# A four-stage transformer stack on one core: a new opening (loads on two queues in order of use, idle products on TensorE), a clip moved to GpSimd, and a new order of all steps

## The chip, the cores and the metric

The kernel runs on one core of one Trainium2 chip. The core has five engines that run side by side: TensorE (PE, matrix products; PEld is its loading of weights), VectorE (DVE), ScalarE (ACT), GpSimd (POOL) and SyncE (SP, which here only issues transfers). Each engine takes its instructions strictly in the order in which the program lists them, and waits on semaphores for the others. The metric is the device time of one execution in microseconds (us), lower is better. Before the change the median of 3 runs is 530.44 us (526.6 to 531.73).

## What is computed

The input is `x` of 16 batches x 128 tokens x 128 features, and a context of 16 x 77 x 128. Each of four stages adds its output to `x`, and each begins with a layer norm:

```python
x = x + _L0_xattn_ref(_layernorm(x), ctx, ctx, ...)   # search for delays
x = x + _L0_ffn_ref(_layernorm(x), ...)               # two layers: local attention and gated feed-forward
x = x + _L1_xattn_ref(_layernorm(x), ctx, ...)        # cross attention both ways, gated mix
x = x + _L1_ffn_ref(_layernorm(x), ...)               # feed-forward with quantised weights and tokens
```

The first stage correlates tokens and context over all shifts, takes the 9 largest of the 128 correlations of a batch, and adds the context, shifted by these delays and weighted, to `x`. The second stage is by far the largest. Each of its two layers projects the tokens to queries, keys and values (8 heads of 64), divides queries and keys by their norm, `t / clip(norm, 1e-12)`, turns them by position (rotary), takes a masked softmax over blocks of 64 keys and the block before, and projects back; a feed-forward follows. All products are in float32, apart from the mask and the quantised last product (bfloat16).

## The kernel before, in words

The 16 batches go in four groups `g` of four batches. A table `ORDER` of 975 words sets the order of everything: a word such as `pq.0.3` names a step (here the query projection), a group and further numbers, and each engine walks the table and issues what it has to do for each word. The table so decides what stands behind what on each engine. Results of TensorE go to 8 PSUM banks; which step gets which bank also follows from the table (`bank_uses`).

The steps that matter here are, for group `g`:

- the search (first stage): `sst` moments of the tokens (DVE, then a power on POOL), `sxn` normalise (DVE), `sct` and `stx` transform context and tokens (PE lines 1407 and 1416, a copy on ACT), `spk` and `spq` project the spectra (PE: a one-row product, line 1425, and four products, line 1430; then DVE), `sco` the correlation and the search for the largest (PE line 1439, a chain of small operations on DVE), `sdw` the delay weights (DVE, then a store to DRAM on SP), `hank` loads them back as a matrix (SP), `vprime` the projected context (PE line 1485), `agg` applies the delays (PE line 1485) and then adds `x` and takes moments (DVE), with the powers on POOL;
- the preparation of weights: `wvo`, `b1` (24 one-column products, PE line 1459), `w1g`, `tables`, `small` (DVE), `magnitudes`, `rounding`; `loads` issues a second set of transfers on SP;
- the attention step `i` (layer and batch): `norm` (DVE) and `yT` (PE turns the tokens, ACT copies), `pq`, `pk`, `pv` (PE line 1476; ACT squares the first two), `ss` (DVE line 1017 sums squares and line 1022 clips them at 1e-24; POOL line 743 raises them to the power -1/2), `rot` (three operations on DVE, lines 1036, 1039 and 1044, then a product by the inverse norm on POOL, line 754), `tq`, `tk` (PE turns them, line 1468), `scores`, `sm` (DVE maximum, ACT exponentials), `nm` (DVE reciprocal, POOL product line 764), `pT`, `o`, `wo`;
- the feed-forward of the second stage (`hs xn hT gu down`) and the last two stages (`z_moments` to `ffn`).

For group 0 the chain search, `agg`, `norm`, `yT` must end before the first projection `pq.0.0` can start; the weights of the first layer must have been loaded for it. In the table of before, most of the search of group 1 and the preparation of weights stand ahead of `pq.0.0`. All loads of the opening are issued by SP in one queue.

## Time and profile before

| what | value |
| --- | --- |
| median of 3 runs | 530.44 us |
| the profiled execution's own time | 531.11 us |
| its span, first to last instruction | 529.3 us (1.8 us lie around it) |
| PE busy | 484.5 us (92%) |
| DVE busy | 457.6 us (86%) |
| ACT busy | 382.8 us (72%) |
| POOL busy | 281.0 us (53%) |
| mean granted TensorE clock | 0.976 |

The profile shows one execution. Its views are: the page (busy time of each engine, and the span in 40 slices, a digit being tenths of a slice), windows (busy time in chosen stretches), the timeline (instructions in order of time, neighbours of one kind merged, with the idle time ahead of them and what ended it in brackets), groups of instructions by line and shape, and the table of transfers. A float32 product shows as two PE records. Matmuls overlap, so a record lasts longer than its distance to the next one.

### The profile page before, as it was taken

How to read it: one execution, taken by the hardware profiler on the slowest of the kernel's cores; microseconds unless marked ns; L12 is line 12 of the kernel's file. 1: busy time of each engine (PE TensorE's matmuls, PEld its weight loads, DVE VectorE, ACT ScalarE, POOL GpSimd, SP SyncE). 2: the span in 40 equal slices, each digit the busy share in tenths (PEclk: the TensorE clock that was granted, in tenths of full speed). 3: DMA queues.
4: the chain of work that ended last, by engine and by line, in shares of the span. 5: the costliest groups of instructions: out<-in, count | busy, mean ns of one | idle time of the engine just before them, and what ended most of it. 6: DMA issues, size and time to landing. Idle time of an engine off the chain costs nothing.

```text
span 529.3 us, 10674 instructions
## 1 busy us (share of the span) xinstructions
PE 484.5 (92%) x3470; PEld 361.0 (68%) x3470; DVE 457.6 (86%) x1317; ACT 382.8 (72%) x1076; POOL 281.0 (53%) x255
## 2 busy tenths in 40 slices
PE   5879799999999999999999999999999999987754
PEld 4556457676768677777777778778767778965543
DVE  1457979999999988998998998899999988799886
ACT  1002378778777979897887799997977999749442
POOL 2001868666877788596669542667465663120100
PEclk9999799999999999999999999999999999999975
DMA  7361100000000000000000000000000000000000
GB/s 253 147 168 32 32 2 2 2 12 2 13 21 2 1 1 1 3 25 1 2 1 1 2 2 1 13 2 3 19 2 1 14 1 2 21 1 1 21 1 20
DMA packets 10881, 11.28 MB, mean 21 GB/s; under 512 B 535, under 2 KB 9931, under 8 KB 10700
## 3 DMA queue, kind: packets, MB, share of 16 engines
q1 hardware_dynamic: 10828, 10.61, 6.4%
q8 instruction: 29, 0.48, 0.4%
q14 instruction: 24, 0.20, 0.1%
HBM read 9.54 MB, written 1.06 MB: 20 GB/s over the span
## 4 chain that ended last, share of the span: by engine, by line
PE 58%; DVE 26%; ACT 8%; issue 4%; POOL 2%; DMA 1%; SPq 0%; DVEq 0%; ACTq 0%
PE bank L1476 19%; PE bank L1468 10%; PE bank L1485 7%; PE bank L1593 4%; PE bank L1560 4%; PE bank L1542 4%; PE bank L1430 2%; ACT prob L1292 2%; PE bank L1425 2%; DVE ssq L1017 2%; DVE nmax L1050 2%; DVE t_cos L1036 2%; DVE t_sin L1039 1%; DVE hconv L1201 1%; DVE gel L1092 1%
## 5 line engine op out<-in xcount | busy, mean ns | idle before, releaser
L743 POOL TENSOR_TENSOR rnorm<-ssqc,minus_half 128x8 f32<-128x8 f32 x64 | 104.8, 1643 | 37.0 <-DVE ssqc L1022 36.9
L1292 ACT ACTIVATE prob<-bank,nmax 128x128 f32<-128x128 f32 x256 | 91.0, 385 | 13.5 <-DVE nmax L1050 13.3
L1476 PE MATMUL bank<-late_weights,yT 128*128 128x512 f32 x192 | 99.6, 615 | 0.1
L754 POOL TENSOR_TENSOR qk<-t_cos,rnorm 128x512 f32<-128x512 f32 x64 | 67.0, 1049 | 53.3 <-issue 29.5
L764 POOL TENSOR_TENSOR prob<-prob,rinv 128x512 f32<-128x512 f32 x64 | 67.7, 1063 | 32.9 <-DVE rinv L1058 32.8
L1292 ACT ACTIVATION_READ_ACCUMULATOR prob<-bank,nmax 128x1 f32 x256 | 57.7, 226 | 0.0
L1050 DVE TENSOR_REDUCE nmax<-bank 128x4 f32<-128x512 f32 x64 | 43.2, 681 | 6.1 <-PE bank L1542 6.0
L1277 ACT ACTIVATE sq<-bank 128x512 f32<-128x512 f32 x64 | 39.4, 623 | 12.2 <-PE bank L1476 11.3
L1044 DVE TENSOR_TENSOR t_cos<-t_cos,t_sin 128x512 f32<-128x512 f32 x64 | 45.9, 716 | 2.2
L1593 PE MATMUL bank<-zT,w1g 128*128 128x256 f32 (+1 forms) x192 | 46.0, 380 | 0.0
L1017 DVE TENSOR_REDUCE ssq<-sq 128x8 f32<-128x512 f32 x64 | 43.2, 675 | 1.7 <-ACT sq L1277 1.5
L1036 DVE TENSOR_TENSOR t_cos<-bank,rope 128x512 f32<-128x512 f32 x64 | 43.5, 679 | 0.0
L1039 DVE TENSOR_TENSOR t_sin<-bank,rope 128x512 f32<-128x512 f32 x64 | 43.5, 679 | 0.0
L1468 PE MATMUL bank<-cst,qk 128*128 128x128 f32 x256 | 39.1, 279 | 3.8 <-POOL qk L754 3.5
L1468 PEld LDWEIGHTS bank<-cst,qk 128*128 128x128 f32 x256 | 30.6, 143 | 17.2 <-issue 10.5
L1255 ACT ACTIVATE probT<-bank 128x512 f32<-128x512 f32 x64 | 38.9, 628 | 4.2 <-PE bank L1468 4.0
L1476 PEld LDWEIGHTS bank<-late_weights,yT 128*128 128x128 f32 x192 | 31.2, 194 | 13.0 <-issue 11.1
L1593 PEld LDWEIGHTS bank<-zT,w1g 128*128 128x128 f32 (+1 forms) x192 | 32.9, 178 | 9.4 <-issue 3.5
L1468 PE MATMUL bank<-cst,prob 128*128 128x128 f32 x256 | 37.7, 275 | 0.6 <-POOL prob L764 0.3
L1468 PEld LDWEIGHTS bank<-cst,prob 128*128 128x128 f32 x256 | 29.7, 140 | 11.1 <-issue 8.3
L1542 PE MATMUL bank<-kT,qT 64*128 64x128 f32 x512 | 37.2, 285 | 0.0
L1542 PEld LDWEIGHTS bank<-kT,qT 64*128 64x128 f32 x512 | 31.1, 187 | 7.5 <-issue 7.5
(199 smaller groups left out, 1092.1 us busy)
## 6 DMA issues: line engine op xcount, KB each, us to landing
late_weights<-in_weights_dram SPq DMA_DIRECT2D x1, 2176.0 KB, 13.1
x<-in_x_dram SPq DMA_DIRECT2D x4, 256.0 KB, 2.7
...
```

The source lines that it names most:

```text
L743: rnorm_ready.raised_by(pool.tensor_tensor(rnorm[:, p, heads], ssqc[:, p, heads], minus_half[:, 0:HEADS], ALU.pow))
L754: qk_ready.raised_by(pool.tensor_tensor(qk[:, p, part, :].rearrange("p (h d) -> p h d", h=HEADS), t_cos[:, p, part, :].rearrange("p (h d) ...
L764: prob_ready.raised_by(pool.tensor_tensor(prob[:, p, s, :, :], prob[:, p, s, :, :], rinv[:, p, HALF * s:HALF * s + HALF].unsqueeze(2).to_b ...
L1017: steps.link(dve, dve.tensor_reduce(ssq[:, p, heads], sq[:, p, part, :].rearrange("p (h d) -> p h d", h=HEADS), AX.X, ALU.add))
L1036: dve.tensor_tensor(t_cos[:, p, part, :].rearrange("p (h d) -> p h d", d=DH), u[:, :].rearrange("p (h d) -> p h d", d=DH), cos, ALU.mult)
L1039: ins = dve.tensor_tensor(t_sin[:, p, part, :].rearrange("p (h c d) -> p h c d", c=2, d=DH // 2), u[:, :].rearrange("p (h c d) -> p h c d" ...
L1050: nmax_ready.raised_by(dve.tensor_reduce(nmax[:, ATTN_AT[(g, i)] % 2, HALF * s:HALF * s + HALF], banks.of(g, ("sim", i, s))[:, :].rearrang ...
L1292: ins = act.activation(prob[:, p, s, h, :], banks.of(g, ("sim", i, s))[:, h * 128:h * 128 + 128], ACT.Exp, bias=nmax[:, p, HALF * s + h:HA ...
L1468: ins = pe.transpose(u[0:rows, n * width:(n + 1) * width], part, (ident if idn is None else idn)[0:width, 0:width])
L1476: ins = pe.matmul(bk.of(g, name)[0:rows, 0:cols], lhsT, rhs, start=(n == 0), stop=(n == len(pairs) - 1))
L1542: ins = pe.matmul(banks.of(g, name)[:, h * 128:h * 128 + 128], qT[64 * s:64 * s + 64, p, h, :], kT[64 * s:64 * s + 64, p, h, :], start=Fal ...
L1593: ins = pe.matmul(banks.of(g, name)[0:HT[j], 256 * n:256 * n + 256], w1g[:, l, at:at + HT[j]], tokens, start=True, stop=True)
```

## The change

- **Loads.** SP no longer issues the constants, the first context, the tables and the scales; ACT issues these four ahead of its other work, on its own queue. SP issues tokens, one row of weights, early weights, transposed context, biases and the first layer's projection weights. The other layer weights and the feed-forward weights go to the step `loads`, which in the new table stands behind `hank.0`.
- **Idle products.** A new step `warm` issues two bfloat16 products of 128x128 by 128x512 on a zeroed operand into a free bank; nobody reads it. The table holds 25 such steps (50 products): 6 ahead of the first transform, 2 behind `sco.0`, 13 behind `vprime.0`, 3 behind `agg.0`, 1 behind `yT.0.0.0`. POOL zeroes the operand first (one memset of 128x512 bfloat16).
- **Clip.** In `ss` the clip goes from DVE (line 1022) to POOL (line 743 of the changed kernel), as a step that POOL waits for before the power; DVE hands over after the sum. There are 64 of them.
- **Order.** The whole table is new.

```diff
 ORDER = """
-    sct.0 sst.0 stx.0 sxn.0 spk.0 wvo.0 spq.0 sco.0 sdw.0 b1.0 w1g.0 tables.0 loads.0 small.0 hank.0 sct.1 vprime.0
+    warm.0.0 warm.0.1 warm.0.2 warm.0.3 warm.0.4 warm.0.5 sst.0 sct.0 sxn.0 wvo.0 spk.0 stx.0 spq.0 sco.0 warm.0.6
 ...
-            load(cst[:, 0:table_at], consts[:, 0:table_at], c_loaded)
-            load(ctx_all[:, 0:NB, :], ctx_in[0:NB].rearrange("b t d -> t b d"), f_ctx_loaded[0])
-            load(cst[:, table_at:], consts[:, table_at:], t_loaded)
-            load(scales[:, :, :, :].rearrange("p a l d -> p (a l d)"), row("scales")[0].partition_broadcast(128),
-            load(w1g[:, :, :].rearrange("p l f -> p (l f)"), packed("w1"), w1_loaded)
-            load(late[:, 3 * INNER:], weights[:, first + 3 * INNER:], rest_loaded)
             def other_loads(g):
                 load(later, x[NB:].rearrange("b t d -> t b d"), later_loaded)
+                load(late[:, 3 * INNER:], weights[:, first + 3 * INNER:], rest_loaded)
+                load(w1g[:, :, :].rearrange("p l f -> p (l f)"), packed("w1"), w1_loaded)
 ...
+            pool.memset(silb[:, 0, :], 0.0).then_inc(warm_set, 1)
 ...
+                rsteps.link(pool, pool.tensor_scalar(ssqc[:, p, heads], ssq[:, p, heads], 1e-24, None, ALU.max))
                 rnorm_ready.raised_by(pool.tensor_tensor(rnorm[:, p, heads], ssqc[:, p, heads],
 ...
-                steps.link(dve, dve.tensor_reduce(
-                    ssq[:, p, heads], sq[:, p, part, :].rearrange("p (h d) -> p h d", h=HEADS), AX.X, ALU.add))
                 if attn_step(g, i, 2):
                     before, j = attn_step(g, i, 2)
                     rnorm_ready.wait(dve, before, 2 * j + part + 1)
-                ssq_ready.raised_by(dve.tensor_scalar(ssqc[:, p, heads], ssq[:, p, heads], 1e-24, None, ALU.max))
+                ssq_ready.raised_by(dve.tensor_reduce(
+                    ssq[:, p, heads], sq[:, p, part, :].rearrange("p (h d) -> p h d", h=HEADS), AX.X, ALU.add))
 ...
+            def load(dst, src, loaded):
+                act.dma_start(dst, src).then_inc(loaded, 16)
+            load(ctx_all[:, 0:NB, :], ctx_in[0:NB].rearrange("b t d -> t b d"), f_ctx_loaded[0])
+            load(cst[:, 0:table_at], consts[:, 0:table_at], c_loaded)
+            load(cst[:, table_at:], consts[:, table_at:], t_loaded)
 ...
+            def keep_busy(g, n):
+                name = ("warm", n)
+                banks.wait_for(pe, g, name)
+                if n == 0:
+                    pe.wait_ge(warm_set, 1)
+                u = banks.of(g, name)
+                banks.fills(g, name, pe.matmul(u[:, :], silb[:, 0, 0:128], silb[:, 0, :], start=True, stop=True))
+                banks.frees(g, name, pe.matmul(u[:, :], silb[:, 0, 0:128], silb[:, 0, :], start=True, stop=True))
```

What the new table does to the queues shows in the order of instructions. On PE, before, this is what stands just ahead of the first projection (`L1476` with `late_weights,yT`); the rows with `cross` (`sct`), `attn` (`stx`), `corr_rows` and `gated` (`spk`, `spq`) and `spec` (`sco`) are all of group 1:

```order
L1407 MATMUL bank<-cst,cross 128x128 x4
L1485 MATMUL bank<-wvo,ctxT 77x128 x4
L1425 MATMUL bank<-corr_rows 128x512
L1430 MATMUL bank<-early_weights,gated 128x128 x4
L1485 MATMUL bank<-vprime,hank 128x128 x4
L1416 MATMUL bank<-cst,attn 128x128 x4
L1425 MATMUL bank<-corr_rows 128x512
L1430 MATMUL bank<-early_weights,gated 128x128 x4
L1468 MATMUL bank<-cst,y 128x128 x2
L1485 MATMUL bank<-wvo,ctxT 77x128 x4
L1439 MATMUL bank<-cst,spec 4x128
L1476 MATMUL bank<-late_weights,yT 128x512
```

And this is PE around the first projection in the changed kernel (the lines have moved by 10; `silb` is the idle product's operand):

```order
L1478 MATMUL bank<-cst,y 128x128 x2
L1709 MATMUL bank<-silb 128x512
L1710 MATMUL bank<-silb 128x512
L1495 MATMUL bank<-wvo,ctxT 77x128 x4
L1486 MATMUL bank<-late_weights,yT 128x512
L1478 MATMUL bank<-cst,y 128x128 x2
L1486 MATMUL bank<-late_weights,yT 128x512 x2
L1417 MATMUL bank<-cst,cross 128x128 x4
L1435 MATMUL bank<-corr_rows 128x512
L1440 MATMUL bank<-early_weights,gated 128x128 x4
L1486 MATMUL bank<-late_weights,yT 128x512
L1478 MATMUL bank<-cst,qk 128x128 x4
```

The search of group 1 (apart from `vprime.1`) now stands behind the first projection, mixed with the next ones; so do the 24 one-column products of `b1`.

On POOL, before, the first powers (`rnorm`) and the first products of the rotary (`qk`) stand like this, behind the two searches:

```order
L729 TENSOR_TENSOR search_rstd<-search_vareps,minus_half 128x4 x2
L734 TENSOR_TENSOR rstd<-vareps,minus_half 128x2 x2
L743 TENSOR_TENSOR rnorm<-ssqc,minus_half 128x8 x4
L754 TENSOR_TENSOR qk<-t_cos,rnorm 128x512 x2
L734 TENSOR_TENSOR rstd<-vareps,minus_half 128x2 x2
```

The same place on POOL in the changed kernel, where `ssqc<-ssq` is the clip:

```order
L734 TENSOR_TENSOR rstd<-vareps,minus_half 128x2 x2
L729 TENSOR_TENSOR search_rstd<-search_vareps,minus_half 128x4
L743 TENSOR_SCALAR ssqc<-ssq 128x8
L744 TENSOR_TENSOR rnorm<-ssqc,minus_half 128x8
L755 TENSOR_TENSOR qk<-t_cos,rnorm 128x512
```

The first product of the rotary no longer has four powers ahead of it but one clip and one power.

On SP, before, these transfers stand between the first layer's weights (`late_weights` 128x1536) and the load of the delay matrix (`hank`):

```order
L628 DMA late_weights<-in_weights_dram 128x1536
L628 DMA w1g<-in_weights_dram 128x1364
L628 DMA late_weights<-in_weights_dram 128x4352
L643 DMA delay_weights<-delay_w 4x256
L628 DMA cross<-in_ctx_dram 77x12x128
L628 DMA attn<-in_x_dram 128x12x128
L628 DMA gated<-in_weights_dram 128x512 x2
L656 DMA ctxF<-in_ctxT_dram 128x308
L652 DMA hank<-delay_weights 77x4x128
```

The same place on SP in the changed kernel:

```order
L631 DMA late_weights<-in_weights_dram 128x1536
L646 DMA delay_weights<-delay_w 4x256
L655 DMA hank<-delay_weights 77x4x128
L659 DMA ctxT<-in_ctxT_dram 128x308
L631 DMA cross<-in_ctx_dram 77x12x128
L631 DMA attn<-in_x_dram 128x12x128
L631 DMA late_weights<-in_weights_dram 128x4352
L631 DMA w1g<-in_weights_dram 128x1364
```

The load of the delay matrix has moved ahead of the second set of loads, and 2.9 MB of weights behind it.

## Rows read from the trace of the kernel before

**Rows 1.** Windows from:to, length; PE, PEld, DVE, ACT, POOL busy (instructions); clock; DMA share, GB/s.

```profile
0.00:49.40 49.40, 36.33 (x130) 27.20 (x130) 21.84 (x94) 4.83 (x8) 5.50 (x13) 1.00 0.49 158
49.40:92.80 43.40, 39.07 (x248) 24.32 (x247) 39.13 (x106) 28.35 (x85) 31.15 (x26) 0.92 0.06 15
...
130.00:410.00 280.00, 278.52 (x2127) 207.63 (x2125) 260.16 (x688) 235.44 (x688) 189.18 (x165) 1.00 0.02 6
...
480.00:529.30 49.30, 29.20 (x181) 21.66 (x179) 40.46 (x129) 25.12 (x52) 2.92 (x4) 0.81 0.04 11
```

**Rows 2.** Timeline: start, us, engine, line, names, shape, count [idle ahead]; first projection.

```profile
42.76 2.07 PE L1425 MATMUL bank<-corr_rows 1*128 1x512 f32 x2
44.76 2.08 PE L1430 MATMUL bank<-early_weights,gated 128*128 128x128 f32 x8
...
49.42 1.37 PE L1476 MATMUL bank<-late_weights,yT 128*128 128x512 f32 x2
```

**Rows 3.** Timeline of PE: the context transforms of two groups, early and later.

```profile
5.70 2.05 PE L1407 MATMUL bank<-cst,cross 77*128 77x128 f32 x8 [5.70 <-DMA cross<-in_ctx_dram]
...
54.28 1.06 PE L1407 MATMUL bank<-cst,cross 77*128 77x128 f32 x8
```

**Rows 4.** Windows, one stretch of the fill; columns as in rows 1.

```profile
61.10:67.00 5.90, 5.81 (x16) 2.81 (x16) 5.08 (x14) 2.18 (x4) 3.89 (x6) 0.50 0.15 44
```

**Rows 5.** Timeline: projections, first powers, first turned queries and the wait before them.

```profile
50.85 3.60 PE L1476 MATMUL bank<-late_weights,yT 128*128 128x512 f32 x8
...
53.69 6.44 POOL L743 TENSOR_TENSOR rnorm<-ssqc,minus_half 128x8 f32<-128x8 f32 x4 [9.57 <-DVE ssqc L1022]
...
61.19 1.12 PE L1468 MATMUL bank<-cst,qk 128*128 128x128 f32 x4 [3.38 <-POOL qk L754]
```

**Rows 6.** Timeline: two of POOL's memsets at the start.

```profile
1.36 0.11 POOL L718 MEMSET minus_half<- 128x16 f32 x1 [0.92 <-POOLq L1729]
...
2.01 0.52 POOL L721 MEMSET gel<- 128x512 f32 x1
```

**Rows 7.** Timeline of PE near the end: bfloat16 and float32 products of one shape.

```profile
519.58 0.61 PE L1468 MATMUL bank<-ident_b,silb 128*128 128x128 bf16 x4 [0.68 <-DVE silb L1212]
519.98 1.06 PE L1468 MATMUL bank<-cst,hconv 128*128 128x128 f32 x4
```

**Rows 8.** Timeline: the search of group 0 on DVE, and the products of `b1`.

```profile
6.25 1.12 DVE L833 TENSOR_SCALAR attn<-x,search_moments,search_rstd 128x128 f32<-128x128 f32 x4 [1.21 <-POOL search_rstd L729]
...
19.29 0.69 DVE L847 TENSOR_TENSOR gated<-bank,gated 128x512 f32<-128x512 f32 x1 [3.60 <-PE bank L1430]
...
21.27 4.72 PE L1459 MATMUL bank<-early_weights,w1g 128*128 128x1 f32 x24
21.38 0.28 DVE L856 COPY corr<-bank 4x128 f32<-4x128 f32 x1 [0.68 <-PE bank L1439]
...
24.24 0.34 DVE L876 TENSOR_SCALAR delay_w<-corr_e,corr_s 4x256 f32<-4x256 f32 x1
```

**Rows 9.** Timeline: group 1's delay weights, from the store to the product that reads them.

```profile
52.84 0.28 SPq L643 DMA_DIRECT2D delay_weights<-delay_w  x1
...
56.65 1.16 PE L1485 MATMUL bank<-vprime,hank 78*128 78x128 f32 x8 [0.46 <-DMA hank<-delay_weights]
```

**Rows 10.** Timeline: group 0 from `agg` to the turned tokens.

```profile
40.55 0.42 DVE L995 TENSOR_TENSOR x<-bank,x 128x256 f32<-128x256 f32 x1
...
43.23 0.60 DVE L975 TENSOR_SCALAR y<-x,meanvar,rstd 128x128 f32<-128x128 f32 x2
...
47.30 0.38 ACT L1264 ACTIVATE yT<-bank 64x256 f32<-64x256 f32 x1 [3.84 <-PE bank L1468]
```

**Rows 11.** Groups by line and shape: busy us, mean ns | idle ahead, and what ended it.

```profile
L743 POOL TENSOR_TENSOR rnorm<-ssqc,minus_half 128x8 f32<-128x8 f32 x64 | 104.8, 1643 | 37.0 <-DVE ssqc L1022 36.9
...
L1022 DVE TENSOR_SCALAR ssqc<-ssq 128x8 f32<-128x8 f32 x64 | 15.9, 249 | 2.2
...
L734 POOL TENSOR_TENSOR hrstd<-hvareps,minus_half 128x2 f32<-128x2 f32 x16 | 11.3, 706 | 6.3 <-DVE hvareps L968 5.6
```

More of the change, by code:

```diff
@@ L149 @@
 INPUT_SLOTS = 3
-PARTS = {"attn": "norm yT pq pk pv ss rot tq tk scores sm nm pT o wo", "ff": "hs xn hT gu down", "pre": "sst sxn sct stx spk spq sco sdw hank loads wvo tables b1 w1g small vprime agg rounding",
+PARTS = {"attn": "norm yT pq pk pv ss rot tq tk scores sm nm pT o wo", "ff": "hs xn hT gu down", "pre": "sst sxn sct stx spk spq sco sdw hank loads wvo tables b1 w1g small vprime agg rounding warm",
          "fin": "z_moments zn zT qc ks vs qs kc vc s1 s2 p1 p2 p1T c2s a s2c g mix mixT quant dT hc h hq hqT ffn"}
@@ new lines @@
+    warm.0.7 sdw.0 hank.0 vprime.0 warm.0.8 warm.0.9 warm.0.10 warm.0.11 warm.0.12 warm.0.13 warm.0.14 warm.0.15
+    warm.0.16 warm.0.17 warm.0.18 warm.0.19 warm.0.20 small.0 tables.0 loads.0 agg.0 norm.0.0 warm.0.21 warm.0.22
+    warm.0.23 norm.0.1 yT.0.0.0 warm.0.24 vprime.1 sst.1 ss.0.0.0 pq.0.0 yT.0.0.1 rot.0.0.0 pq.0.1 sxn.1 pk.0.0
+    ss.0.0.1 sct.1 rot.0.0.1 ss.0.1.0 spk.1 rot.0.1.0 pq.0.2 tq.0.0 ss.0.1.1 stx.1 pk.0.1 pq.0.3 pk.0.2 ss.0.2.0
+    rot.0.1.1 tk.0.0 rot.0.2.0 ss.0.2.1 spq.1 tq.0.1 scores.0.0 tk.0.1 sm.0.0.0 sco.1 sdw.1 pv.0.0 scores.0.1 pv.0.1
@@ new lines @@
+    sm.0.0.1 pk.0.3 rot.0.2.1 nm.0.0.0 hank.1 sm.0.1.0 nm.0.0.1 sm.0.1.1 ss.0.3.0 b1.0 rot.0.3.0 nm.0.1.0 tk.0.2
+    pT.0.0.0 agg.1 pT.0.0.1 nm.0.1.1 sct.2 tq.0.2 pv.0.2 ss.0.3.1 o.0.0 pT.0.1.0 norm.1.0 sst.2 tq.0.3 wo.0.0
+    yT.1.0.0 scores.0.2 pT.0.1.1 rot.0.3.1 norm.1.1 pq.1.0 pk.1.0 o.0.1 sm.0.2.0 ss.1.0.0 pk.1.1 tk.0.3 w1g.0
+    rot.1.0.0 nm.0.2.0 ss.1.0.1 wo.0.1 sm.0.2.1 vprime.2 tq.1.0 scores.0.3 rot.1.0.1 pv.0.3 sm.0.3.0 hs.0.0.0
+    nm.0.2.1 pT.0.2.0 sm.0.3.1 magnitudes.0 xn.0.0.0 nm.0.3.0 pq.1.1 spk.2 rounding.0 hT.0.0.0 tk.1.0 pT.0.2.1
@@ new lines @@
+    agg.2 tq.0.6 o.0.5 pv.0.6 sm.1.3.0 wo.0.5 pk.0.7 sm.1.3.1 pT.1.2.0 norm.2.0 hs.0.1.0 down.1.0.0 ss.0.7.1 pv.0.7
+    rot.0.7.0 xn.0.1.0 yT.1.1.0 nm.1.3.0 spq.3 rot.0.7.1 yT.2.0.0 vprime.3 pT.1.2.1 tk.0.6 nm.1.3.1 ss.2.0.0 pq.2.0
+    o.1.2 pq.2.1 rot.2.0.0 pT.1.3.0 ss.2.0.1 pk.2.0 rot.2.0.1 tk.0.7 pT.1.3.1 scores.0.6 tq.0.7 sm.0.6.0 ss.2.1.0
+    sm.0.6.1 wo.1.2 hT.0.1.0 vs.0.0 nm.0.6.0 scores.0.7 o.1.3 rot.2.1.0 sm.0.7.0 sco.3 pq.1.4 pk.2.1 nm.0.6.1 wo.1.3
+    tk.2.0 pv.2.0 ss.2.1.1 pT.0.6.0 ks.0.0 ss.1.4.0 tq.2.0 sm.0.7.1 hs.1.0.1 nm.0.7.0 rot.2.1.1 pk.1.4 pT.0.6.1
@@ L682, in _ @@
             load_tokens(0)
[L683 to L684 removed]
+            first = WEIGHT_AT["wqkv"][0]
             load(corr_rows[:, :, :].rearrange("p a n -> p (a n)"), rows_in[:, 0:512], w_loaded)
[L686 removed]
             load(early[:, :], packed("corr_w", "conv_b"), w_loaded)
```

144 lines of the change are left out of this document (67 added, 77 removed).

## Prediction

> **What bounds the kernel now.** I read the page first (PE 92% busy, DVE 86%), then windows, since a mean over the span hides where PE stands still. From 130 to 410 us PE is busy for 278.5 of 280 us at the full clock, DVE for 260.2 [rows 1]: here PE's own work is the bound, and neither a shorter clip nor a better order can win much. The losses are at both ends. From 0 to 49.4 us, where the first projection starts [rows 2], PE shows 36.3 us of work [rows 1], but that work is slow: the eight records of the context transform took 2.05 us at 5.70 and 1.06 us at 54.28 [rows 3]. So PE ran the opening at the lower of its two levels (1.2 GHz against 2.4 GHz), although the column of the granted clock reads 1.00 there; I go by durations. From 49.4 to 92.8 us the attention pipeline fills: DVE is busy for 39.1 of 43.4 us, PE for 39.1, part of it at a granted clock of 0.50 [rows 1, 4], which followed a wait of PE for the first rotary product (3.38 us idle), and ahead of that stood four powers on POOL, 6.44 us [rows 5]. From 480 us to the end PE has 29.2 us of work in 49.3 [rows 1]: the tail, a chain of small steps.
>
> So I split the span of 529.3 us at the first projection: 49.4 us of head and 479.9 us behind it. The rest of the profiled execution's own time, 1.8 us, lies around the span. That execution (531.11 us) stands 0.67 us above the median of the three runs, less than my sum can resolve.
>
> **The change, part by part: the head.** The new head is a chain. I work it out first with the full clock from the end of the first idle products on.
>
> - Idle products: POOL starts its memsets at 1.36, and one of 128x512 takes 0.52 [rows 6], so PE can start at 1.9. The trace has no such product. Four bfloat16 products of 128 columns took 0.61 us where four float32 ones took 1.06 [rows 7], and a float32 record of 512 columns takes 3.60/8 = 0.45 us at the full clock [rows 5]; so one of bfloat16 lies between 0.2 and 0.45 us at the full clock and twice that at the low one. I take the lower, that is 0.43 us at the low clock: 12 products end at 1.9 + 5.1 = 7.0. The first transform waited for its data until 5.70 [rows 3]; now it waits 1.3 us longer, which is the price of these six steps.
> - Context transform 1.06 [rows 3] and `wvo`, four float32 records of 128 columns, half of 1.06 [rows 7]: 8.6. DVE has the normalised tokens at 6.25 + 1.12 = 7.4 [rows 8], so nothing waits for them.
> - Context spectrum, token transform, token spectrum: half of the durations at the low clock, (2.07 + 2.08)/2 = 2.1, 1.06, and 2.1 [rows 2, 3]: 13.9. ACT's copies lie beside the one-row products.
> - DVE, twice 0.69 [rows 8]: 15.2; the correlation product, some 0.3, 15.5; from there to the delay weights as before, 21.38 to 24.58, 3.2 us [rows 8]: 18.7.
> - Store and load back: from the issue at 52.84 to the product at 56.65, 3.8 us [rows 9]: 22.5. Group 0's load no longer stands behind the second set of loads on SP. PE meanwhile does 2 + 13 idle pairs (15 x 0.43 = 6.5) and `vprime.0` (1.1, eight records as in `agg` [rows 9]), from 15.5 to 23.1: half a microsecond past the data.
> - `agg` 1.1: 24.2. From the addition at 40.55 to the end of the first normalisation at 43.83 took 3.3 us, part of it behind other DVE work [rows 10]; I take 3.0: 27.2. The turn, some 0.3, and two copies of 0.38 [rows 10]: 28.3. With the hand-overs between engines I put the first projection at **29 us**. It was at 49.4.
>
> **What moves behind the first projection.** Group 1's two transforms and two spectra, at the low clock 2.05 + 2.05 + 2 x (2.07 + 2.08) = 12.4 us [rows 2, 3], and the 24 products of `b1`, 4.72 [rows 8]. At the full clock that is 17.1/2 = **8.6 us** of PE work, put into a part that PE bounds, so I count all of it. DVE gets the matching steps there too.
>
> **The clip.** DVE loses 64 clips, 15.9 us [rows 11]. In the middle PE hides that, so I count it at nothing; in the fill 12 clips, 12 x 0.249 = 3.0 us, leave the engine that gets group 1's search. POOL gains 64 clips. Their price is not in the trace: below, a memset of 16 columns costs 0.11 [rows 6], above, a power of 8 columns 1.64; the nearest two-input row is the power of 2 columns, 0.71 [rows 11], and I take 0.4. POOL is free for 43.4 - 31.2 = 12.2 us of the fill [rows 1], 1.0 us for each of the 12 clips, so this is hidden; above 1.0 it isn't. [...]
>
> **The fill.** The first rotary product no longer stands behind four powers but behind one clip and one power, some 4.4 us earlier, and PE has group 1's transforms for that gap. So the wait of 3.38 us goes [rows 5], and with it perhaps the fall of the clock, worth half of 5.9 us [rows 4]. But DVE was idle for only 4.3 us of this stretch [rows 1], and gets more work. I count 3 us won, between 0 and 6. What is late next is the moments of group 1's tokens, which DVE does just ahead of the first `ss`: they need the second load of tokens, now issued right behind group 0's delay matrix. The loads of the other weights follow, far ahead of `wo.0.0`.
>
> **The sum.** 29.0 + 479.9 + 8.6 - 3.0 = 514.5 us of span, and with 1.8 around it **516 us**. The tail I leave as it is: no edit shortens its steps.
>
> **Rivals.**
>
> - *The clock rises late.* Its rise is what the idle products are for, and the trace is of two minds. It was high for the projections from 50.85 on [rows 5], after work that had begun by 42.76 [rows 2]; but the transform at 5.70 and the products at 21.27, in an opening that was busy too, were slow [rows 3, 8]. The Trainium skill, TensorE: Matmul & The Clock Gate, What's actually happening, says that the throttled state is the default and sustained activity releases it; by that rule the first six pairs do it and the sum above stands, and by these rows it needn't be so. If only the 13 pairs do it, every product up to them doubles: the correlation ends at 22.8, the two pairs and `vprime.0` at 26.7, and the 13 pairs, half of them slow, take 8.4; `agg` ends at 36.2 and the first projection is at 40: 40 + 479.9 + 8.6 - 3 + 1.8 = **527 us**, and 530 if the fill wins nothing.
> - *The idle products never raise it* (slower). Then they only stand in the way: 15 pairs at the low clock are 12.9 us from 22.8 on and `vprime.0` 2.2, the delay weights' round trip ends long before them, `agg` ends at 40.1, the first projection is at 44, and 44 + 479.9 + 8.6 + 1.8 = **534 us**. It decides from a first projection later than 49.4 - 8.6 = 40.8 us. Against it: PE has risen before, on work that was no denser.
> - *POOL becomes the bound of the fill.* At the price of a power, 1.64 us, 12 clips need 19.7 us where 12.2 are free: 7.5 us lost, **524 us**. Against it: a comparison with a constant is not a power, and the two-column power takes 0.71.
> - *More is won.* The fill gives 6 us back and the first projection is at 28: 512 us; if the lighter DVE also helps at the end of the middle and in the tail, 508.
>
> **How the numbers follow.** Forecast, 510 to 521: 0.58. More won, below 510: 0.09. POOL, or a new order that waits a little more in the middle (2% of 280 us would be 5.6 us), 521 to 525: 0.12. Late clock, 525 to 531: 0.15. Never, or worse: 0.06. The range that leaves out 2 in 10 goes from 509 to 528. A measurement of this kernel can tell about 1% from no change: below 525 is faster, 0.79; within, 0.16; above 536, 0.05, since of the last case only the worse half is that slow.
>
> **What would show it.** The first projection between 27 and 32 us, the context transform at about 7 us with eight records in some 1.1 us, the wait ahead of `agg` near nothing, no wait of 3 us ahead of the first turned queries, and a granted clock near 1.0 up to the tail show the steps right. The first projection after 35 us shows the clock wrong; a clip over 1.0 us on POOL shows that step wrong; PE busy for clearly less than 99% between 110 and 390 us would say that the new order costs what I left out.

## The result, and the profile after

| | kernel before | changed kernel |
| --- | --- | --- |
| median of 20 runs | 530.38 us (526.09 to 533.13) | 526.52 us (525.25 to 529.12) |
| ratio of the two, 95% interval | | 0.9933 (0.9916 to 0.9950) |
| the profiled execution's own time, its span | 531.11 us, 529.3 us | 529.08 us, 527.3 us |

The change wins 0.7%, where 2.7% was forecast: within the 1% that I had called no change, and inside the range (509 to 528). Executions of the changed kernel differ by up to 4 us (those of the kernel before by 7) and the profiled one is among the slowest, so 2.6 us of what its rows show are not in the median.

The page of the changed kernel, part 1, answers to the table of before:

```profile
PE 488.3 (93%) x3518; PEld 361.1 (68%) x3520; DVE 448.2 (85%) x1253; ACT 381.6 (72%) x1073; POOL 300.0 (57%) x320
```

DVE lost 9.4 us of work, POOL gained 19.0. Windows of the changed kernel (columns as in [rows 1]): the head up to the first projection, the fill, the middle, the last 49.3 us, and then four short stretches:

```profile
0.00:32.52 32.52, 26.06 (x117) 15.47 (x120) 14.16 (x65) 3.63 (x6) 4.94 (x13) 0.90 0.52 142
32.52:84.50 51.98, 48.63 (x313) 32.66 (x311) 47.42 (x131) 29.90 (x93) 38.08 (x40) 0.90 0.21 76
130.00:410.00 280.00, 275.90 (x2116) 205.63 (x2115) 248.59 (x636) 234.30 (x683) 196.84 (x203) 1.00 0.02 5
...
478.00:527.30 49.30, 31.39 (x171) 24.21 (x170) 37.50 (x120) 22.70 (x48) 2.85 (x4) 0.67 0.04 11
10.10:13.60 3.50, 3.50 (x17) 3.28 (x17) 0.69 (x1) 0.00 (x0) 0.00 (x0) 0.51 0.01 2
...
17.00:20.40 3.40, 2.71 (x9) 1.61 (x11) 2.42 (x13) 0.40 (x1) 0.00 (x0) 0.50 0.00 0
51.10:54.50 3.40, 3.40 (x12) 1.14 (x11) 2.94 (x12) 2.27 (x11) 2.65 (x3) 0.50 0.00 0
61.30:68.20 6.90, 6.90 (x33) 5.39 (x32) 6.58 (x30) 4.32 (x12) 6.65 (x10) 0.51 0.13 39
```

The first projection is at 32.52 us instead of 49.42 [rows 2], 16.9 us earlier, and the whole span is only 2.0 us shorter. The granted clock is 0.50 or 0.51 (the lower level) twice in the head and twice in the fill, and its mean over the last 49.3 us is 0.67 where it was 0.81 [rows 1]. The middle lets PE stand still for 4.1 of 280 us, before for 1.5 [rows 1].

To see where the other 14.9 us went, stages must be cut at equal work, not at equal times. So I gave each kind of PE record its mean distance to the next one between 110 and 300 us, where PE hardly waits, left the idle products out, and summed from the end: 452 us of work in both orders. The stages below end where 400, 140 and 30 us of this work are left. The forecast's column is its own sum cut the same way: 42.6 us of fill before, 8.6 moved in, 3.0 won, all else as before.

| stage (us) | before | forecast | changed kernel | forecast missed by |
| --- | --- | --- | --- | --- |
| head: to the first projection | 49.4 | 29.0 | 32.5 | 3.5 |
| fill: on to 400 us of work left | 42.6 | 48.2 | 52.0 | 3.8 |
| 400 to 140 us left | 262.1 | 262.1 | 263.2 | 1.1 |
| 140 to 30 us left | 111.5 | 111.5 | 113.7 | 2.2 |
| tail: 30 us left to the end | 63.7 | 63.7 | 65.9 | 2.2 |
| span | 529.3 | 514.5 | 527.3 | 12.8 |

### The profile page after: what moved, and what is told of

Its sections match the earlier page's. It is cut to its first block, busy times and chain, and to the rows that moved or that the text cites. A ratio compares the mean times of both kernels' runs of the same rounds, so it can differ in the third digit from the quotient of the medians.

```text
span 527.3 us, 10762 instructions
## 1 busy us (share of the span) xinstructions
PE 488.3 (93%) x3518; PEld 361.1 (68%) x3520; DVE 448.2 (85%) x1253; ACT 381.6 (72%) x1073; POOL 300.0 (57%) x320
## 3 DMA queue, kind: packets, MB, share of 16 engines
HBM read 9.54 MB, written 1.06 MB: 20 GB/s over the span
## 4 chain that ended last, share of the span: by engine, by line
PE 60%; DVE 21%; ACT 8%; POOL 5%; issue 4%; DMA 1%; DVEq 0%; POOLq 0%; ACTq 0%
PE bank L1486 19%; PE bank L1478 11%; PE bank L1495 8%; PE bank L1552 5%; PE bank L1570 5%; PE bank L1603 4%; POOL rnorm L744 2%; DVE hconv L1201 2%; POOL qk L755 2%; PE bank L1547 2%; DVE hconv L1199 2%; PE bank L1440 1%; ACT prob L1292 1%; PE bank L1590 1%; PE bank L1435 1%
## 5 line engine op out<-in xcount | busy, mean ns | idle before, releaser
L744 POOL TENSOR_TENSOR rnorm<-ssqc,minus_half 128x8 f32<-128x8 f32 x64 | 108.1, 1689 | 5.3
L755 POOL TENSOR_TENSOR qk<-t_cos,rnorm 128x512 f32<-128x512 f32 x64 | 66.6, 1042 | 42.5 <-issue 37.7
L1478 PEld LDWEIGHTS bank<-cst,qk 128*128 128x128 f32 x256 | 30.7, 143 | 17.1 <-issue 8.5
L1603 PEld LDWEIGHTS bank<-zT,w1g 128*128 128x128 f32 (+1 forms) x192 | 32.5, 178 | 8.4 <-issue 2.2
```

Source lines behind the costliest of these rows:

```text
L744: rnorm_ready.raised_by(pool.tensor_tensor(rnorm[:, p, heads], ssqc[:, p, heads], minus_half[:, 0:HEADS], ALU.pow))
L755: qk_ready.raised_by(pool.tensor_tensor(qk[:, p, part, :].rearrange("p (h d) -> p h d", h=HEADS), t_cos[:, p, part, :].rearrange("p (h d) ...
L1478: ins = pe.transpose(u[0:rows, n * width:(n + 1) * width], part, (ident if idn is None else idn)[0:width, 0:width])
L1603: ins = pe.matmul(banks.of(g, name)[0:HT[j], 256 * n:256 * n + 256], w1g[:, l, at:at + HT[j]], tokens, start=True, stop=True)
```

## The experiments

Each kernel was timed beside the kernel before on the same chip, whose median was between 529.9 and 531.0 us there. Stages are those of the table above. In the diffs `hum.0.n.r` is a new step that issues 2r bfloat16 products of 128x128 by 128x256 on constants into one free bank; nobody reads it.

**Without the idle products.** The 25 steps are taken out of the table, all else is the changed kernel.

```diff
-    warm.0.0 warm.0.1 warm.0.2 warm.0.3 warm.0.4 warm.0.5 sst.0 sct.0 sxn.0 wvo.0 spk.0 stx.0 spq.0 sco.0 warm.0.6
+    sst.0 sct.0 sxn.0 wvo.0 spk.0 stx.0 spq.0 sco.0 sdw.0 hank.0 vprime.0 small.0 tables.0 loads.0 agg.0 norm.0.0
...
```

> The changed kernel without its 25 idle steps. Theory A (they raise the clock): the context transform at about 5.7 us takes 2.05 us for eight records again, all products up to the first projection are at the low clock, and the first projection comes at about 36 us instead of 32.5: 530 us or more. Rival B (the 13 steps end at 26.45 us, right where agg starts, so agg waits for them and not for the delay matrix): agg starts well ahead of 26.45 and the first projection comes at 29 to 32: 524 to 526.5.

Measured 530.49 us, ratio to before 1.0015 (0.9994 to 1.0035): without them nothing of the gain is left. The timeline of PE in this kernel (an execution of 532.1 us), first transform, `agg` and first projection:

```profile
5.10 2.04 PE L1415 MATMUL bank<-cst,cross 77*128 77x128 f32 x8 [5.10 <-DMA cst<-in_constants_dram]
...
28.48 2.05 PE L1493 MATMUL bank<-vprime,hank 78*128 78x128 f32 x8 [5.44 <-DMA hank<-delay_weights]
...
36.14 1.35 PE L1484 MATMUL bank<-late_weights,yT 128*128 128x512 f32 x2
```

Every product up to there is slow again, and the first projection comes at 36.14, as theory A had put it. The idle products do raise the clock, and they pay.

**Old loads.** All opening loads go back to SP's one queue, in the order of before.

```diff
             load_tokens(0)
-            first = WEIGHT_AT["wqkv"][0]
+            table_at, first = CONST_COLS["rope"][0], WEIGHT_AT["wqkv"][0]
+            load(cst[:, 0:table_at], consts[:, 0:table_at], c_loaded)
...
+            load(late[:, 3 * INNER:], weights[:, first + 3 * INNER:], rest_loaded)
...
-            load(ctx_all[:, 0:NB, :], ctx_in[0:NB].rearrange("b t d -> t b d"), f_ctx_loaded[0])
-            load(cst[:, 0:table_at], consts[:, 0:table_at], c_loaded)
```

> The changed kernel with all opening loads back on SP's one queue in the order of the kernel before. The tokens then land at 3.55 us again instead of 4.58, but the 2.9 MB of weights are on the way while the delay matrix is stored and loaded back, and that load stands behind their issue on SP. Theory A (the loads are worth something): agg later than 26.5 us, first projection at 34 us or later, 528 to 531 us. Rival B (the new loads cost, since the tokens land a microsecond later and the idle products cover the rest): 524.5 to 526. Rival C (no difference, the delay matrix is as early): 526 to 527.5.

Measured 524.82 us, ratio 0.9890 (0.9871 to 0.9909). Timelines, first of the changed kernel, then of this one:

```profile
4.58 0.87 DVE L823 BATCH_NORM_STATS2 search_stats<-x 128x6 f32<-128x128 f32 x4 [4.58 <-DMA x<-in_x_dram]
...
6.91 1.06 PE L1417 MATMUL bank<-cst,cross 77*128 77x128 f32 x8
...
26.45 1.06 PE L1495 MATMUL bank<-vprime,hank 78*128 78x128 f32 x8
```

```profile
3.69 0.87 DVE L828 BATCH_NORM_STATS2 search_stats<-x 128x6 f32<-128x128 f32 x4 [3.69 <-DMA x<-in_x_dram]
...
22.56 1.13 PE L1490 MATMUL bank<-vprime,hank 78*128 78x128 f32 x8
...
28.70 1.02 PE L1481 MATMUL bank<-late_weights,yT 128*128 128x512 f32 x2
```

The tokens land 0.89 us earlier from one queue, and the search starts that much earlier; the clock also held through the head of this execution, so most of the 3.9 us of `agg` is not the loads. The load of the delay matrix was not late, though 2.9 MB of weights were issued ahead of it. So the new loads win nothing here: by its time this is rival B, and a second comparison further down shows no difference. The Trainium skill, DMA: Bandwidth & Descriptors, Issuing engines are not separate DMA queues, says that transfers from several engines run on the same DMA engines and interleave; the 4.58 against 3.69 us agree.

**Clip back on DVE**, all else as in the changed kernel.

```diff
-                rsteps.link(pool, pool.tensor_scalar(ssqc[:, p, heads], ssq[:, p, heads], 1e-24, None, ALU.max))
...
+                ssq_ready.raised_by(dve.tensor_scalar(ssqc[:, p, heads], ssq[:, p, heads], 1e-24, None, ALU.max))
```

> The changed kernel with the clip back on DVE, all else as in the changed kernel. Theory A (the clip moved for nothing, either way): between 525.5 and 528 us, beside 526.5 of the changed kernel: the fill takes at most 3.0 us of DVE work back and PE hides part of it. Rival B (the lighter DVE is the whole gain of the change, since DVE is busy for 95% of the stretch behind 290 us): 530 or more. Rival C (the clip of 0.24 us and the hand-over in POOL's line, which each rotary product waits for, cost the missing microseconds): 524 or less.

Measured 538.87 us, ratio 1.0176 (1.0138 to 1.0215): 12.4 us slower than the changed kernel, for 64 clips, and 8 us slower than the kernel before: far outside theory A, and more than rival B had asked for. Waits of PE by what they wait for (us in total, times, longest) from 400 to 140 us left, in this kernel and then in the changed one:

```profile
PE bank L1425 <- DVE attn L832: 2.2, 1, 2.2
PE bank L1477 <- DVE zn L974: 1.8, 1, 1.8
PE bank L1477 <- DVE xn L974: 1.5, 3, 1.1
PE bank L1589 <- DVE y L1066: 0.9, 2, 0.6
```

```profile
PE bank L1426 <- DVE attn L834: 1.2, 1, 1.2
PE bank L1478 <- DVE xn L976: 1.1, 3, 0.4
PE bank L1478 <- DVE zn L976: 0.5, 1, 0.5
```

This stage grows from 263.2 to 270.1 us, and PE stands still in it for 9.1 us instead of 3.7. Head and fill grow by 3.4 us (the granted clock is 0.50 from 46.7 to 60.4 us), the rest by 2.0. DVE was busy for 247.2 of the 270.1 us: an engine with 8% of idle time still ends PE's waits.

**Clip on POOL alone**, in the kernel before, with nothing else changed.

```diff
+                rsteps.link(pool, pool.tensor_scalar(ssqc[:, p, heads], ssq[:, p, heads], 1e-24, None, ALU.max))
...
-                ssq_ready.raised_by(dve.tensor_scalar(ssqc[:, p, heads], ssq[:, p, heads], 1e-24, None, ALU.max))
```

> The kernel before with nothing changed but the clip, which goes from DVE to POOL. Theory A (hidden on both engines): 529.5 to 531.5 us beside 530.4, the 64 clips 0.24 us each on POOL as in the changed kernel. Rival B (DVE's 15.9 us are worth something where DVE is busy for 95%, behind 290 us): 526 to 528. Rival C (the first rotary product then stands behind four powers and four clips, 1.0 us more): 531.5 to 533.

Measured 535.48 us, ratio 1.0092 (1.0059 to 1.0124): slower than any of the theories had it. The profiled execution was the fastest of the six (531.76, the others 535.3 to 536.2). Its fill takes 44.4 us instead of 42.6, and every other stage differs from before by less than 0.7. PE's wait ahead of the first turned queries is 4.79 us instead of 3.38 [rows 5], as rival C had it, since the rotary product now stands behind four powers and four clips:

```profile
62.41 1.12 PE L1469 MATMUL bank<-cst,qk 128*128 128x128 f32 x4 [4.79 <-POOL qk L756]
```

Where the other executions lose 4 us more is not shown; their mean granted clock was 0.959 to 0.966 where this one had 0.974, so the clock is a candidate.

**No clip at all**, in the kernel before and in the changed one.

```diff
-                rnorm_ready.raised_by(pool.tensor_tensor(rnorm[:, p, heads], ssqc[:, p, heads],
+                rnorm_ready.raised_by(pool.tensor_tensor(rnorm[:, p, heads], ssq[:, p, heads],
...
```

> The kernel before with the 64 clips left out on both engines (this leaves out the guard against a norm of zero); the power reads the sums directly. Theory A (in the table before, a clip on DVE lies beside PE's work and costs nothing): 529 to 531 us beside 530.4. Rival B (DVE's 15.9 us count, as the 12 us suggest that the clip on DVE cost in the new table): 518 to 526.

> The changed kernel with the 64 clips left out on both engines (this leaves out the guard against a norm of zero); the power reads the sums directly. Theory A (0.24 us of clip per power on POOL are hidden by POOL's idle time): 525.5 to 527.5 us beside 526.5. Rival B (they stand in the line sum, power, rotary product, turn, and POOL takes 7 us of work for each 8.7 us of PE in an attention step, so part of POOL's added 19 us shows): 519 to 524.

Before without clips: 526.68 us, ratio 0.9939 (0.9911 to 0.9967). Changed kernel without clips: 526.26 us, ratio 0.9930 (0.9909 to 0.9951), beside 0.9933 with them. Theory A holds in the changed kernel; in the kernel before the time lies between the two, closer to rival B. So in the new table the clips on POOL cost nothing that can be measured, and in the old one the clips on DVE cost 3 to 4 us (2.6 of them behind the fill, where the stages from 400 to 30 us left take 371.0 instead of 373.6 us). By groups of the changed kernel (busy us, mean ns, idle ahead) one clip is 0.28 us on POOL, where it took 0.25 on DVE [rows 11]:

```profile
L744 POOL TENSOR_TENSOR rnorm<-ssqc,minus_half 128x8 f32<-128x8 f32 x64 | 108.1, 1689 | 5.3
...
L743 POOL TENSOR_SCALAR ssqc<-ssq 128x8 f32<-128x8 f32 x64 | 17.7, 277 | 27.5 <-DVE ssq L1021 27.4
```

**Old order behind the fill.** The new table up to `hs.0.0.0`, and behind it every remaining step in the order of the table before; in a second kernel the clip is also back on DVE behind this seam.

```diff
     rot.1.0.0 nm.0.2.0 ss.1.0.1 wo.0.1 sm.0.2.1 vprime.2 tq.1.0 scores.0.3 rot.1.0.1 pv.0.3 sm.0.3.0 hs.0.0.0
-    nm.0.2.1 pT.0.2.0 sm.0.3.1 magnitudes.0 xn.0.0.0 nm.0.3.0 pq.1.1 spk.2 rounding.0 hT.0.0.0 tk.1.0 pT.0.2.1
+    magnitudes.0 spk.2 sxn.2 stx.2 pq.1.1 pv.1.0 nm.0.2.1 sm.0.3.1 pT.0.2.0 xn.0.0.0 nm.0.3.0 spq.2 pT.0.2.1
...
```

> The changed kernel with the new table up to hs.0.0.0 (first feed-forward step) and behind it all remaining steps in the order of the table before. Theory A (the rest of the new table lets PE stand still: 4 us between 290 and 410, 2 us more than before in 410 to 470): PE busy for over 99% of 290 to 410 again, 519 to 523 us. Rival B (whatever the table, what is saved ahead is given back behind, at DVE's rate and in the tail): 525 to 528. Rival C (the seam between the two tables costs): over 528, with PE waits just behind 83 us.

> As the run with the new table up to hs.0.0.0 and the old one behind it (526.1), but the clip is on POOL only for the five attention steps ahead of the seam, and on DVE behind it, as in the table before. Theory A (behind the seam the old table was fitted to a clip on DVE; a clip on POOL cost it 3.7 us there: from 400 us of remaining PE work to the end 437.2 us in the kernel before, 440.9 in that run): 521.5 to 523.5. Rival B (what is saved ahead is given back in the tail whatever is done): 525 to 527.

Measured 526.13 us, ratio 0.9928 (0.9903 to 0.9954), and 526.69 us, ratio 0.9913 (0.9888 to 0.9938). Theory A failed in both, as far as the medians go, and both times lie in the range of rival B. The stages of the first say why: from 400 to 30 us left the old order took 374.5 us where the new one took 376.9, but the tail, in the very words of the table before, took 66.6 instead of 63.7. The same tail in the kernel before and here (windows):

```profile
465.60:529.30 63.70, 40.62 (x246) 30.47 (x245) 54.19 (x178) 32.72 (x70) 4.37 (x6) 0.85 0.03 9
```

```profile
457.40:524.00 66.60, 45.88 (x247) 34.80 (x245) 54.51 (x178) 33.53 (x70) 4.30 (x6) 0.77 0.03 8
```

PE does the same work in 45.9 us of busy time instead of 40.6, at a granted clock of 0.77 instead of 0.85. That turned the question from the order to the clock. In both kernels PE waited for 1.9 us right at the seam; in the one with the split clip the clock fell there. The last experiment mends that.

**Idle products in the fill.** 16 bfloat16 products of 256 columns ahead of `tk.0.1`, where PE had waited for 2.3 us, and one ahead of each of the 12 one-column products of `b1` (the 24 that were counted so far are their records, two each).

```diff
-    rot.0.1.1 tk.0.0 rot.0.2.0 ss.0.2.1 spq.1 tq.0.1 scores.0.0 tk.0.1 sm.0.0.0 sco.1 sdw.1 pv.0.0 scores.0.1 pv.0.1
+    rot.0.1.1 tk.0.0 rot.0.2.0 ss.0.2.1 spq.1 tq.0.1 scores.0.0 hum.0.0.8 tk.0.1 sm.0.0.0 sco.1 sdw.1 pv.0.0
...
+                            pe.matmul(banks.of(g, "b1")[:, 256:512], silb[:, 0, 0:128], silb[:, 0, 0:256],
+                                      start=True, stop=True)
```

> The changed kernel with idle products in the fill: 16 of 256 columns ahead of the second turned keys, where PE waited for 2.3 us, and one of 256 columns ahead of each of the 12 one-column products of b1 (1.3 us more work). In the changed kernel the clock stood at the low level from 51.1 to 54.5 and from 61.3 to 68.2. Theory A (the missing 4 us of the fill are the clock): it stays at the high level there; 10.2 us at half speed are worth 5.1, less 1.3: 522 to 524 us. Rival B (the fill is bound by the rotary's line on DVE and POOL, the clock only follows): the clock stays up and the time doesn't move, 526 to 528. Rival C: the clock falls all the same.

Measured 523.79 us, ratio 0.9898 (0.9861 to 0.9935). Rows of the changed kernel's timeline show what stood ahead of three falls, at 17.0, 51.1 and 61.3 us (two waits, and one-column products); the wait of 1.58 us began ahead of the first and ended in it. Ahead of the fourth, at 10.1 us, there were only a wait of 0.36 us and the one-row products of `spk`. The row that stands alone is of the new kernel: the same wait of 1.58 us, and no fall of the clock. So such a wait is a place where the clock can fall, not one where it must. The windows of the new kernel, below the rows, show the clock at the high level through head and fill:

```profile
8.55 0.45 PE L1458 MATMUL bank<-early_weights,bv_cols 128*77 128x128 f32 x2 [0.36 <-DVE bv_cols L883]
8.93 1.12 PE L1435 MATMUL bank<-corr_rows 1*128 1x512 f32 x2
...
17.36 0.59 PE L1449 MATMUL bank<-cst,spec 128*4 128x128 f32 x2 [1.58 <-DVE spec L852]
...
50.93 1.00 PE L1478 MATMUL bank<-cst,qk 128*128 128x128 f32 x4 [2.29 <-POOL qk L755]
...
57.67 2.45 PE L1469 MATMUL bank<-early_weights,w1g 128*128 128x1 f32 x24
```

```profile
15.61 0.38 PE L1449 MATMUL bank<-cst,spec 128*4 128x128 f32 x2 [1.58 <-DVE spec L852]
```

```profile
0.00:29.52 29.52, 23.78 (x118) 13.39 (x119) 14.16 (x65) 3.63 (x6) 4.95 (x13) 1.00 0.55 145
...
29.52:78.70 49.18, 46.66 (x340) 31.63 (x338) 47.48 (x131) 29.77 (x93) 38.03 (x40) 1.00 0.24 87
```

The fill takes 49.2 us, of which 1.3 are the idle products between those of `b1`: 47.9 where the forecast had 48.2. The head, in which nothing was changed, happened to keep the clock in this execution: 29.5 where the forecast had 29.0. Theory A holds, and the forecast's own working of head and fill was right for a clock that stays up.

**Idle products in the tail**, in the changed kernel (57 pairs at 16 places) and in the kernel before (42 pairs at 13).

```diff
-    hc.3.0.0 hc.3.0.1 hc.3.0.2 hc.3.0.3 h.3.0 h.3.1 quant.3.1 hq.3.0 dT.3.1 hc.3.1.0 hc.3.1.1 hc.3.1.2 hc.3.1.3
...
+    hc.3.0.3 hum.0.9.12 h.3.0 h.3.1 quant.3.1 hq.3.0 hum.0.10.1 dT.3.1 hum.0.11.1 hc.3.1.0 hc.3.1.1 hc.3.1.2
```

> The changed kernel with 57 pairs of idle products of 256 columns (0.22 us a pair at the full clock) in the tail, at the 16 places where PE waited behind 470 us, each for less than the wait. In the changed kernel the clock fell at 484.6 and 505.1 and was low for 34 us; before it fell at 507 and was low for 21 us. Theory A (what was saved ahead is lost to the clock in the tail: some 9 to 11 us of the chain that ends last are PE at the low clock): the clock stays up and the time is 521 to 523.5. Rival B (the tail is DVE's chain, and the turns and copies between are set by hand-overs): 525.5 to 527.5. Rival C (the idle products stand in the way of late steps): over 528.

> The kernel before with nothing added but the 42 pairs of idle products in its tail. Theory A (the clock in the tail costs both kernels alike, and so explains nothing of the difference between them): 526 to 528 us beside 530.5. Rival B (in the kernel before the clock falls 20 us later, so there is less to win): 529 to 530.5.

Changed kernel: 522.65 us, ratio 0.9864 (0.9839 to 0.9889). Kernel before: 529.64 us, ratio 0.9963 (0.9932 to 0.9995). The tail of the changed kernel, without and with them:

```profile
461.40:527.30 65.90, 43.57 (x246) 34.23 (x244) 53.24 (x176) 33.02 (x69) 4.93 (x7) 0.75 0.03 9
```

```profile
458.20:520.50 62.30, 48.77 (x360) 38.86 (x359) 53.33 (x176) 32.53 (x69) 4.94 (x7) 0.97 0.03 10
```

3.6 us, at a granted clock of 0.97 instead of 0.75, with DVE's work the same. In the kernel before, rival B holds, there is less to win. Its tail with them:

```profile
463.90:527.20 63.30, 45.02 (x330) 34.84 (x328) 54.60 (x178) 32.27 (x70) 4.35 (x6) 0.99 0.03 9
```

The granted clock goes from 0.85 to 0.99 and the tail from 63.7 to 63.3 us: not every fall of the clock is worth filling, and those in the last 22 us of the kernel before were worth 0.4 us in these profiles.

**Both, and the head too.** First the idle products of fill and tail in one kernel, then with four more steps of two products in the head: one ahead of `spk.0`, three ahead of `sco.0`.

```diff
-    warm.0.0 warm.0.1 warm.0.2 warm.0.3 warm.0.4 warm.0.5 sst.0 sct.0 sxn.0 wvo.0 spk.0 stx.0 spq.0 sco.0 warm.0.6
+    warm.0.0 warm.0.1 warm.0.2 warm.0.3 warm.0.4 warm.0.5 sst.0 sct.0 sxn.0 wvo.0 warm.0.25 spk.0 stx.0 spq.0
+    warm.0.26 warm.0.27 warm.0.28 sco.0 warm.0.6 warm.0.7 sdw.0 hank.0 vprime.0 warm.0.8 warm.0.9 warm.0.10
...
```

> The changed kernel with the idle products of both runs, in the fill (16 of 256 columns, and 12 between the one-column products of b1) and at 16 places of the tail. Theory A (one cause: the clock falls again where PE has nothing to do): the clock stays up from the first rise to the last 20 us; head 29.5, fill 49.7 with its added work, 376.4 from there to the tail, tail 62.3, together 518 and 1.8 around it: 519 to 521 us. Rival B (fill and tail are bound by chains of other engines, and the two gains overlap): 522 to 524.

> The changed kernel with the idle products in fill and tail, and four more steps of two idle products in the head: one ahead of spk.0 (0.4 us longer), three ahead of sco.0, where PE waited 1.6 us for DVE. Theory A (the head's 3.5 us beyond the forecast are the clock, which falls there in most executions): it stays up from 7 us on, the first projection is at 29.5 to 30.5 us in the profile, and the median is 520 to 521 us. Rival B (the clock falls all the same, or the added steps cost what they win): 522 to 523.5.

Fill and tail: 522.45 us, ratio 0.9845 (0.9818 to 0.9872), which by its time is rival B. Its windows show another reason, though: the fill takes 49.1 us at the high level, and what is missing is the head, where the clock fell as in the changed kernel:

```profile
0.00:32.47 32.47, 26.46 (x118) 15.52 (x119) 14.15 (x65) 3.63 (x6) 4.94 (x13) 0.89 0.52 149
10.20:13.60 3.40, 3.40 (x17) 3.18 (x17) 0.69 (x1) 0.07 (x1) 0.00 (x0) 0.51 0.01 4
17.00:20.40 3.40, 3.13 (x11) 1.71 (x12) 2.42 (x13) 0.40 (x1) 0.00 (x0) 0.50 0.00 0
32.47:81.60 49.13, 46.63 (x340) 31.63 (x338) 47.43 (x131) 29.70 (x93) 37.97 (x40) 1.00 0.21 76
```

With the head's gaps filled as well: 520.89 us, ratio 0.9814 (0.9784 to 0.9845), and the windows from the rise of the clock to the last 10 us:

```profile
7.10:79.30 72.20, 66.87 (x451) 43.74 (x451) 60.07 (x187) 32.11 (x98) 39.45 (x42) 1.00 0.31 100
79.30:508.90 429.60, 413.19 (x3159) 313.08 (x3158) 380.73 (x1040) 345.44 (x972) 257.63 (x268) 1.00 0.02 6
...
0.00:30.13 30.13, 25.31 (x125) 14.11 (x127) 14.16 (x65) 3.63 (x6) 4.95 (x13) 1.00 0.54 151
```

The clock falls nowhere before 508.9 us in this execution, and in all six the mean granted clock was 0.993 or more, where the 20 of the changed kernel had 0.953 to 0.969. This is the changed kernel as the forecast had imagined it, 5.6 us faster than as it is. How much of it the four steps in the head bring is not shown: the intervals of the last two kernels overlap, and the clock also held through the head of some kernels without these steps.

**Joined.** Old order behind the seam with the clip split, idle products in fill and tail; then the same with the loads on one queue and two projections (`pq.1.1`, `pv.1.0`) moved ahead of `stx.2`, for which PE had waited at the seam. Between them, the changed kernel with the idle products in fill and tail and the old loads. Of the last kernel the move of the two projections is shown.

```diff
-    hs.0.0.0 magnitudes.0 spk.2 sxn.2 stx.2 pq.1.1 pv.1.0 nm.0.2.1 sm.0.3.1 pT.0.2.0 xn.0.0.0 nm.0.3.0 spq.2
+    hs.0.0.0 magnitudes.0 spk.2 sxn.2 pq.1.1 pv.1.0 stx.2 nm.0.2.1 sm.0.3.1 pT.0.2.0 xn.0.0.0 nm.0.3.0 spq.2
```

> As the run with the clip split at the seam, with the idle products in the fill (16 of 256 columns, and 12 between the one-column products of b1) and 42 pairs in the tail, placed where the old tail waits. If the three gains add (3.7 for the split, 2.7 for the fill, 3.9 for the tail, from 526.1): 515 to 518 us. If the fill and the tail only take turns in bringing the same thing (the clock's fall comes wherever PE is first late): 519 to 523.

> The run before this with all opening loads on SP's one queue, as in the kernel before. Theory A (the loads cost 0.8 us of the head through the tokens that land later, and more only where the clock fell on it): 517.5 to 520, the first projection at 28.7. Rival B (with the clock held, the loads make no difference): 519.5 to 521.

> New table up to hs.0.0.0 and the old one behind it, clip on POOL ahead of the seam and on DVE behind it, idle products in fill and tail, loads on SP's one queue, and two projections moved ahead of the token transform that PE waited 1.9 us for at the seam. If each part keeps its worth: 28.7 head, 49.5 fill, 373 to the tail, 62 tail: 513 to 517 us. If PE only waits elsewhere: 518 to 521.

520.77 us, ratio 0.9814 (0.9790 to 0.9839): not all of the gains added. With the new order and the old loads 522.03 us, ratio 0.9846 (0.9824 to 0.9868), above both ranges that were expected and no different from the new loads (in its profile the clock fell in the head, so the first projection was at 31.6). And the last **515.58 us, ratio 0.9730 (0.9704 to 0.9755)**, the fastest of all, 10.9 us under the changed kernel. Its windows, cut at the same stages:

```profile
0.00:29.05 29.05, 23.20 (x119) 13.10 (x119) 14.15 (x65) 3.63 (x6) 4.95 (x13) 1.00 0.80 245
29.05:78.30 49.25, 46.74 (x338) 31.58 (x337) 47.55 (x130) 29.84 (x93) 38.10 (x40) 1.00 0.10 29
78.30:340.10 261.80, 258.20 (x1972) 191.74 (x1972) 240.16 (x647) 219.37 (x641) 177.61 (x153) 1.00 0.02 5
340.10:451.70 111.60, 110.56 (x886) 87.37 (x880) 101.64 (x290) 97.01 (x269) 60.56 (x55) 1.00 0.03 8
451.70:513.60 61.90, 46.49 (x330) 36.03 (x328) 54.10 (x178) 32.39 (x70) 4.39 (x6) 0.95 0.03 9
```

Two things were changed from the first of the three to the last. In the profiles the head is 0.8 us shorter, and the stage from 400 to 140 us left 3.4, where the first still had the wait at the seam and a fall of the clock in it.

Behind the fill the old order takes 261.8 + 111.6 = 373.4 us, as in the kernel before (373.6), where the new order takes 376.9. The same two stages before and in the changed kernel:

```profile
92.00:354.10 262.10, 258.72 (x1984) 192.27 (x1982) 241.19 (x655) 220.48 (x650) 179.79 (x157) 1.00 0.02 6
354.10:465.60 111.50, 110.57 (x885) 87.42 (x882) 101.65 (x291) 96.96 (x270) 60.54 (x55) 1.00 0.03 8
```

```profile
84.50:347.70 263.20, 259.50 (x1965) 191.91 (x1965) 232.09 (x597) 218.05 (x629) 190.69 (x197) 1.00 0.02 5
347.70:461.40 113.70, 110.53 (x885) 86.85 (x884) 101.34 (x287) 97.01 (x278) 61.39 (x64) 1.00 0.03 8
```

At the full clock in both, PE stands still for 3.2 instead of 0.9 us in the second stage, in waits of at most 0.8 us for DVE and POOL.

## Why the prediction was wrong

**The step that failed** is the one that the head's chain opens with: "the full clock from the end of the first idle products on", and the granted clock "near 1.0 up to the tail". The clock did rise when it said (the first transform at 6.91 us, eight records in 1.06), and each duration at the high level was right. But I treated the rise as one event, after which the clock stays. [Rows 4] showed a fall after a wait of 3.4 us, and I priced that place only; I did not ask where else PE would stand still or have thin work once the opening was short. In the changed kernel it does so ahead of `sco.0` (1.58 us), ahead of `tk.0.1` (2.29 us), in the one-column products of `b1`, now in the fill, and through the tail. In the profiled execution this cost 3.5 us in the head, 3.8 in the fill and 2.2 in the tail, 9.5 of the 12.8 us that the forecast missed. The Trainium skill, TensorE: Matmul & The Clock Gate, HAM oscillation — how this bites in real kernels, says that after idle stretches the throttle comes back and its price is paid each time; the runs agree, 5.6 us for filling the gaps. I had cited the same page for the rise alone.

**Point by point.**

- Head, 29 us forecast, 32.5 measured: 3.5 us, the clock; 29.5 (fill run), 29.1 (joined run) where it held. The small terms were right: an idle product at the low clock 0.43 us, the store and load back some 4.4 us from the start of `delay_w` (18.14 to 22.56 with the old loads) where the sum had 0.3 + 3.8. The 13 idle steps behind `vprime.0` ended with the data where the clock held. In the changed kernel, where a fall had delayed them, they ran to 26.45 us; by the 2.8 us from the load's issue to `agg` in the fill run the data were there at some 25.3 (an estimate), so `agg` waited for idle products.
- Fill, "3 us won": 0.8 lost instead, a miss of 3.8, again the clock; with it held, 47.9 us where the forecast had 48.2 (7.8 us moved in and so 2.5 won, two small errors that nearly cancel). The wait for the first turned queries is gone, as predicted; the next late thing was not the moments of group 1 but the rotary product of `tk.0.1` on POOL.
- Moved work, 8.6 us: 442.6 us of valued PE work behind the first projection instead of 434.8, so 7.8.
- Clip, 0 us: right for POOL's price (0.28 us, nothing without it) in the new table. "In the middle PE hides that" was wrong as a rule: on DVE the clips cost 12.4 us in the new table, 3 to 4 in the old.
- Middle, left at nothing, the second step that failed: 3.3 us lost between 400 and 30 us left with the new order, of which 2.3 are PE standing still between 140 and 30; gone in the last kernel with the old order (373.4), nearly so in the first (374.5), while the two between, with the split clip, lost some 3 us at the seam. The sign was there: PE is busy for 275.5 us, 98.4%, between 110 and 390 us, before for 277.6. The rival had it as a price of up to 5.6 us, too low in chance.
- Tail, left as it is: 2.2 us lost to the clock, 1.4 won with it held (62.3).

The parts close: with the clock held, the span is 518.7 us. Against the forecast's 514.5, head and fill have 79.3 instead of 77.2 (1.7 of it added idle products), the new order takes 377.1 instead of 373.6, the tail 62.3 instead of 63.7: 2.1 + 3.5 - 1.4 = 4.2.

**Rivals.** None of them was the main cause. The clock rose neither late nor never; POOL did not become the bound; the new order waits in the middle, with 3.3 us; the mechanism that I did not list is a clock that rises on time and falls again. The sign of the forecast was right, its size was not.

**What stays open.** Why one and the same wait is followed by a fall of the clock in one execution and not in another; why the clock fell some 20 us later in the tail of the kernel before than in the same words of the table behind the new opening; where the kernel before with the clip on POOL loses 4 us; and whether the loads' 0.9 us reach the time (1.7 us in one comparison, nothing that can be told in the other).
